# A delta-rule kernel: output moved into the next turn, one 32-row block by transpose, another order in a turn's second part

**Trace summary.** One profiled execution on the slowest core, in us unless ns is written; L12 is line 12 of the kernel. 1 busy time (PEld: TensorE's weight loads), 2 busy tenths in 40 slices (PEclk: granted clock), 3 DMA queues, 4 the chain that ended last, 5 costly groups with the idle time before them and its releaser, 6 DMA issues.

```text
span 4535.2 us, 93208 instructions
## 1 busy us (share of the span) xinstructions
PE 4091.2 (90%) x32914; PEld 2709.2 (60%) x32914; DVE 3013.7 (66%) x6409; ACT 1967.2 (43%) x4156; POOL 1644.9 (36%) x1479
## 2 busy tenths in 40 slices
PE   5999999999999999579999999989999999989998
PEld 4545555555555555347666767767676677667666
DVE  3555555555555555487777867867677678778677
ACT  2444444444444443244534435444445445444454
POOL 2111111111111111145454645555464556456454
PEclk9999999999999999798898998998998989989999
DMA  2000000000000000111111111111111111111111
GB/s 99 1 15 1 15 1 15 1 15 1 15 1 15 1 15 1 62 30 32 28 32 24 31 33 31 24 45 19 31 38 21 40 24 31 34 31 24 45 19 35
DMA packets 316505, 110.49 MB, mean 24 GB/s; under 512 B 290096, under 2 KB 303664, under 8 KB 315184
## 3 DMA queue, kind: packets, MB, share of 16 engines
q1 hardware_dynamic: 315968, 103.69, 9.7%
HBM read 77.45 MB, written 26.74 MB: 23 GB/s over the span
## 4 chain that ended last, share of the span: by engine, by line
PE 35%; DVE 11%; issue 5%; ACT 4%; POOL 1%; DMA 1%; SPq 1%; DVEq 0%; POOLq 0%; ACTq 0%
PE d_ps L1780 6%; DVE d_acc L1465 4%; PE d_ps L1856 3%; PE d_ps L1979 3%; PE d_ps L1964 3%; PE d_ps L1999 3%; PE d_ps L1818 2%; PE d_ps L1758 2%; PE d_ps L1893 1%; PE d_ps L1835 1%; PE d_ps L1907 1%; PE d_ps L1827 1%; DVE d_pw L1568 1%; PE d_ps L1797 1%; DVE d_AT L1514 1%
## 5 line engine op out<-in xcount | busy, mean ns | idle before, releaser
L229 POOL TENSOR_TENSOR f_qk<-f_m 128x512 f32<-128x512 f32 x128 | 162.8, 1272 | 1463.7 <-DVE f_m L412 1463.7
L1465 DVE SCALAR_TENSOR_TENSOR d_acc<-d_ps,d_cw,d_acc 128x511 f32<-128x511 f32 (+2 forms) x630 | 468.3, 744 | 81.8 <-ACT d_acc L1248 65.9
L1780 PE MATMUL d_ps<-d_xnT,d_wqkv 128*128 128x512 f32 x840 | 478.6, 700 | 0.2 <-DVE d_acc L1465 0.2
L312 ACT ACTIVATE f_pr<-f_sm,f_nb,f_qsc 128x256 f32<-128x256 f32 (+1 forms) x512 | 289.1, 566 | 160.9 <-DVE f_nb L440 159.1
L689 PE MATMUL f_ps<-f_m,f_w 128*128 128x512 f32 (+1 forms) x768 | 338.5, 595 | 22.6 <-DVE f_m L484 22.6
L1248 ACT ACTIVATE d_acc<-d_ps,d_cw 128x512 f32<-128x512 f32 x210 | 162.4, 774 | 396.6 <-PE d_ps L1780 394.7
L1126 POOL TENSOR_TENSOR d_rn<-d_ss,d_mhalf 128x8 f32<-128x8 f32 x137 | 236.5, 1726 | 253.2 <-DVE d_ss L1486 250.6
L434 DVE CUSTOM_DVE_ANT_0 f_sm<-f_ps,f_mask 128x256 f32<-128x256 f32 (+1 forms) x512 | 179.2, 387 | 210.4 <-PE f_ps L604 207.2
L1121 POOL TENSOR_TENSOR d_qk<-d_m 128x512 f32<-128x512 f32 x138 | 174.8, 1266 | 380.2 <-DVE d_m L1476 372.6
L1283 ACT ACTIVATE d_m<-d_qk 128x512 f32<-128x512 f32 x138 | 86.7, 628 | 421.3 <-POOL d_qk L1121 421.3
L689 PEld LDWEIGHTS f_ps<-f_m,f_w 128*128 128x128 f32 (+1 forms) x768 | 134.4, 178 | 222.9 <-issue 187.1
(11 more groups left out here) (210 smaller groups left out, 9694.0 us busy)
## 6 DMA issues: line engine op xcount, KB each, us to landing
d_wqkv<-in_dwqkv SPq DMA_DIRECT2D x36, 768.0 KB, 4.6
blocks_scratch<-d_LT SPq DMA_DIRECT2D x136, 64.0 KB, 2.0
d_T<-inverse_scratch SPq DMA_DIRECT2D x136, 64.0 KB, 2.2
f_xin<-in_x SPq DMA_DIRECT2D x9, 512.0 KB, 4.1
d_xnT<-xnT_scratch SPq DMA_DIRECT2D x9, 512.0 KB, 5.3
d_xnG<-xnT_scratch SPq DMA_DIRECT2D x9, 512.0 KB, 6.6
d_LB<-blocks_scratch SPq DMA_DIRECT2D x68, 64.0 KB, 2.8
inverse_scratch<-d_TB SPq DMA_DIRECT2D x68, 64.0 KB, 5.0
```

What stands on the lines that cost most here:

```text
L312: nc.scalar.activation(pr[:, u % AHEAD, j, k0:], sm[:, u % AHEAD, j, k0:], ACT.Exp, bias=nb[:, u % AHEAD, j:j + 1], scale=qsc[:, 0, w, h:h ...
L1465: V.scalar_tensor_tensor(out=a[:, k:], in0=ps[:, CV_BANK[n], 0:T - k], scalar=cw[:, X, s * CT + t, TAPS - 1 - k:TAPS - k], in1=a[:, k:], o ...
L1780: last = mm(ps[:, CV_BANK[n], :], wqkv[:, X, k, t * P:(t + 1) * P], xnT[:, k, :], start=k == 0, stop=k == KC - 1)
```

**Starting point.**

| what | before |
|---|---|
| median of 3 runs | 4524.77 us (4518.47 to 4541.54) |
| the profiled execution's own time / its span | 4536.98 us / 4535.2 us |
| TensorE busy | 4091.2 us, 90% |
| VectorE busy | 3013.7 us, 66% |
| ScalarE busy | 1967.2 us, 43% |
| GpSimd busy | 1644.9 us, 36% |
| granted TensorE clock, mean of the span | 0.939 of full speed |
| convolution matmul records (L1780) | 840, of 700 ns in the mean |

**Task.**

```
def step(S, inp):                       # _delta_rule, over the tokens, 16 heads of 64
    qt, kt, vt, at, bt = inp
    ot = einsum('bhd,bhde->bhe', qt, S) + D_param * sum(qt * kt) * vt
    kS = einsum('bhd,bhde->bhe', kt, S)
    S_new = at * (S - bt * outer(kt, kS)) + bt * outer(kt, vt)
    return S_new, ot
...
q, k, v = silu(causal_conv(x @ W)), q and k rotated and normalised; alpha, beta from x
on = o * rsqrt(mean(o * o) + EPS) * onorm_w
s = (g * silu(on)).reshape(Bb, Tt, H * DH) @ Wo
...
xn = layernorm(x)                       # x: 8 images of 512 tokens x 256
s = delta_attention(xn)
g = silu(two_layer_local_attention(xn))
return x + s * g
```

**Change tried.** The loop no longer treats groups beyond the last: the turns are written for any subset of the four stages, three of them with a shrinking set close the run, and the loop runs over 7 images. The output of an image moves into the second part of the next image's first turn, its two matmul halves behind the convolutions 0 and 1, its transposes behind convolution 3; `z` gets the place of `gate` and the squares that of `m12`, so that no buffer waits for it. The transposed lower 32-row block, which TensorE computed with 16 products per group into PSUM and VectorE scaled, is now a VectorE transpose of the block in `Rf` that ScalarE has copied. The diagonal copies into T64 go from VectorE to ScalarE. On VectorE the T32 difference comes ahead of convolution 2 and the rotation of chunk 1 behind convolution 5. The plain key and query transposes of chunk 0 go in front of the first `carried` and `solve`.

```diff
 # on VectorE; the other engines likewise
-        tail(2, 2, 0, 1, 0)
-        with dve.Fori(0, B) as b:
-            for s in range(NG):
-                i = b * NG + s
-                tiles(i + 2, (s + 2) % NG, b + (s + 2) // NG, (i, s, b))
-                tail(i + 3, (s + 3) % NG, b + (s + 3) // NG, i + 2, i + 1, (i, s, b))
-                if s == NG - 1:
-                    output(b)
+        def turn(b, step):
+            now, mid, made, conv = (group(b, step + k) for k in range(4))
+            tiles(made, now)
+            tail(conv, made, mid, now)
+        for step in range(-3, 1):
+            turn(0, step)
+        with dve.Fori(0, B - 1) as b:
+            for step in range(1, NG + 1):
+                turn(b, step)
+        for step in range(1, NG):
+            turn(B - 1, step)
+        for m in range(KC):
+            output(B - 1, m)
+        output_end(B - 1)
+    def group(b, k):
+        if isinstance(b, int) and not 0 <= b * NG + k < B * NG:
+            return None
+        return b * NG + k, k % NG, b + k // NG
+    def done(now):
+        return now[2] - 1 if now and now[1] == 0 and late(now[2], 1) else None
 # VectorE, tail
             conv_items(i, s, range(0, 1))
+            output(done(now), 0)
             gates(gated)
             conv_items(i, s, range(1, 2))
+            output(done(now), 1)
             merge16_mid(mid[0])
             substitute(sub[0])
-            conv_items(i, s, range(2, 3))
             merge16_end(mid[0])
+            conv_items(i, s, range(2, 3))
             gates_end(gated)
             conv_items(i, s, range(3, 4))
-            merge32(inv)
+            output_end(done(now))
             substitute_end(sub[0])
             merge32_end(mid[0])
             intake(i, s, bt, 0)
             conv_items(i, s, range(4, 5))
             norms(i, s, bt, 0)
-            intake(i, s, bt, 1)
             conv_items(i, s, range(5, 6))
+            intake(i, s, bt, 1)
 # VectorE, merge32_end
-            dve.wait_ge(t32_ps, 1 + i + 1)
-            V.tensor_scalar(T64[32:64, :, 0:32], ps[32:64, 0, :].rearrange("p (q t) -> p q t", q=NQ), -1.0, None,
-                            ALU.mult).then_inc(t64_rdy, 1)
+            dve.wait_ge(rf_b, 1 + 2 * i + 1)
+            V.transpose(T64[32:64, :, 0:32], Rf[0:32, :, 32:64]).then_inc(b32_rdy, 1)
 # ScalarE, tail, behind g_copies(.., 1)
+        def diagonal64(i):
+            act.wait_ge(b32_rdy, 1 + 3 * i + 1)
+            act.wait_ge(y64_ps, 1 + i)
+            for r in range(2):
+                q = slice(32 * r, 32 * r + 32)
+                A(T64[q, :, q], T32[q, :, :], ACT.Copy).then_inc(t64_rdy, 1)
 # TensorE
-            q2 = slice(32, 64)
-            for m in range(NQ):
-                last = mm(ps[q2, 0, 32 * m:32 * m + 32], R32[q2, m, :], Y32[q2, m, :], start=True, stop=True)
-            last.then_inc(t32_ps, 1)
 ...
+                if made and c == 0:
+                    plain_T(*made, c)
                 if now:
                     carried(*now, c)
 ...
             conv(*conv_g, 0)
+            output(put, now[0], 0)
             merge16(mid[0], mid[1] % 2, 0)
             conv(*conv_g, 1)
+            output(put, now[0], 1)
 ...
             conv(*conv_g, 3)
+            output_T(put)
             merge32(mid[0], mid[1] % 2)
```

More of the change, by code:

```diff
@@ new lines, in _ @@
+        sp.dma_start(flat(xio), io["x"][0, :, :, :]).then_inc(x_in, 16)
+        def turn(b, step):
+            now, mid, sub, conv, load = (group(b, step + k) for k in range(5))
+            if sub:
+                inverse_io(sub[0], sub[1] % 2)
+            if conv and load:
+                conv_weights(load[0], load[1])
+            if now and now[1] == 0 and conv:
+                sp.dma_start(flat(xnT), scratch["xnT"][now[2] + 1, :, :, :]).then_inc(xn_in, 16)
+            if now and now[1] == 2 and conv:
+                sp.wait_ge(g_ps, 1 + val(mid[0], 2, 2))
+                sp.sem_inc(passed, 1)
+                sp.dma_start(flat(xnG), scratch["xnT"][now[2] + 1, :, :, :]).then_inc(xg_in, 16)
+            if done(now) is not None:
+                store(done(now))
+                sp.wait_ge(zT_ps, 1 + 2 * now[2])
+                sp.sem_inc(passed, 1)
+                sp.dma_start(flat(gate), scratch["gate"][now[2], :, :, :]).then_inc(gate_in, 16)
+                sp.wait_ge(out_st, 1 + now[2] * 16)
+                sp.sem_inc(passed, 1)
+                sp.dma_start(flat(xio), io["x"][now[2], :, :, :]).then_inc(x_in, 16)
+            if sub:
+                inverse_back(sub[0])
@@ L1186, in merge32, with tiles @@
             pool.wait_ge(rf_a, 1 + 4 * i + 4)
-        def tiles(i, s, bt, now=None):
+        def tiles(made, now):
             for c in range(NT):
-                prepare_q(i, s, bt, c)
-                if c + 1 < NT:
-                    decay_rhs(i, s, bt, c + 1)
+                if made:
+                    prepare_q(*made, c)
+                    if c + 1 < NT:
+                        decay_rhs(*made, c + 1)
                 if now:
                     recur(*now, c)
[L1196 to L1200, removed]
+                if made:
+                    if c + 1 < NT:
+                        normalise(*made, c + 1)
+                    prepare_k(*made, c)
+                    if c + 2 < NT:
+                        rotate(*made, c + 2)
         def begin(i, s, bt):
@@ L1207, in begin, with turn @@
             rotate(i, s, bt, 1)
[L1209 to L1217, removed]
-                tiles(i + 2, (s + 2) % NG, b + (s + 2) // NG, (i, s, b))
[L1219 to L1222, removed]
+        def turn(b, step):
+            now, mid, made, conv = (group(b, step + k) for k in range(4))
+            tiles(made, now)
+            if now:
+                gate_heads(now[0], now[1])
+                gate_heads_end(now[0], now[1])
+            if mid:
+                merge32(mid[0])
+            if conv:
+                begin(*conv)
+        for step in range(-3, 1):
+            turn(0, step)
+        with pool.Fori(0, B - 1) as b:
+            for step in range(1, NG + 1):
+                turn(b, step)
+        for step in range(1, NG):
+            turn(B - 1, step)
     @block.scalar
@@ L1320, in out_heads_T @@
         def out_heads_T(i, s, bt):
+            if s == 0 and late(bt, 1):
+                act.wait_ge(wo_ps, 1 + KC * bt)
             for k in range(CT):
@@ L1353, in _, with tiles @@
         gates_end(0)
-        def tiles(i, s, bt, now=None):
+        def tiles(made, now):
             for c in range(NT):
-                if c > 0:
-                    decay_exp(i, s, bt, c)
+                if made and c > 0:
+                    decay_exp(*made, c)
                 if now:
                     recur(*now, c)
[L1361 to L1366, removed]
+                if made:
+                    prepare(*made, c)
+                    if c + 2 < NT:
+                        squares(*made, c + 2)
+                    intake(*made, c)
@@ L1368, in tail @@
+        def tail(conv, mid, now):
+            gated = conv[2] if conv and conv[1] == 0 and now else None
             if now:
                 out_squares(*now)
[L1370 to L1377, removed]
+            if conv:
+                i, s, bt = conv
+                first_tap(i, s, 0)
+                first_tap(i, s, 1)
+                silu(i, 0)
+            if gated is not None:
+                gates(gated)
+            if mid:
+                g_copies(mid[0], mid[1], 0)
+            if conv:
+                silu(i, 1)
@@ L1378, in tail @@
             if now:
                 out_heads(now[0], now[1])
[L1380 to L1389, removed]
+            if conv:
+                first_tap(i, s, 2)
+            if gated is not None:
+                gates_end(gated)
+            if conv:
+                first_tap(i, s, 3)
+                silu(i, 2)
@@ L1390, in tail @@
+            if mid:
+                merge32(mid[0])
+            if conv:
+                silu(i, 3)
+            if mid:
+                g_copies(mid[0], mid[1], 1)
+                diagonal64(mid[0])
             if now:
                 out_heads_T(*now)
[L1392 to L1409, removed]
-        act.wait_ge(init1, 1 + 5)
[L1411 to L1416, removed]
+            if mid:
+                merge32_end(mid[0])
@@ new lines, in tail, with turn @@
+            if conv:
+                first_tap(i, s, 4)
+                squares(i, s, bt, 0)
+            if mid:
+                merge64(mid[0])
+            if conv:
+                silu(i, 4)
+                first_tap(i, s, 5)
+            if mid:
+                merge64_end(mid[0])
+            if conv:
+                silu(i, 5)
+                decay_exp(i, s, bt, 0)
+                squares(i, s, bt, 1)
+        def turn(b, step):
+            now, mid, made, conv = (group(b, step + k) for k in range(4))
+            tiles(made, now)
+            tail(conv, mid, now)
@@ L1419, in _ @@
```

(199 more changed lines are left out.)

200 lines of the change are left out of this document (65 added, 135 removed).

**Outcome.** New time over old: 0.9956, so close to no change.

The changed kernel takes 4514.06 us in the median of 20 runs (4503.15 to 4537.17), the kernel before in the same comparison 4531.14 us (20 runs, 4518.17 to 4563.15): ratio 0.9956, 95% interval 0.9938 to 0.9973. That is 17 us less, where 180 less had been forecast. The two profiled executions have spans of 4535.2 and 4518.7 us, 16.5 apart.

A forecast was written before the change was run, and what follows sets the result against it. The prediction took the in-order lists of TensorE and VectorE, waiting for each other, to bound each turn. Savings of 80 (closing turns), 58 (each turn) and 42 us (output) made 4525 minus 180, about 4345 us, range 4285 to 4415.

The forecast's parts named there:

- TensorE and VectorE wait for each other, so a turn ends when both lists are through: Delta phase: TensorE busy about 94% of an ordinary turn, VectorE 85%; each runs its list in order.
- The new order frees about 2 us in 29 turns, 58 less: Each turn: TensorE's waits and transposed-block products and VectorE's diagonal copies shrink or go, about 2 us in 29 turns, 58 less.
- the two terms for the turns and the outputs: Delta phase: 58 us less from the new order in 29 turns, and 42 less from covering the output's latency.
- The output behind the convolutions covers 6 us in seven images, 42 less: Output: its matmuls cost TensorE 13.99 us anywhere, but latency around them can be covered, 6 us for seven images, 42 less.
- The closing turns return 80 us: Last three turns and closing output: without preparation nothing reads, 159 us in place of 238.8, so 80 less.
- The other side: Delta phase: VectorE falls behind, turns grow 4 us (116 in all), drain returns only 60, giving 4580 us; slower 0.03.

**Why the prediction was wrong.**

The forecast was 4345 us. The measured outcome, 4514 us for 4531, is the balance of a gain of the forecast kind and of a loss in TensorE's clock, and the main cause of the shortfall is one of the reorderings: on VectorE the rotation of chunk 1 was moved behind convolution 5. With that pair of calls put back and everything else of the change kept, the kernel took 4366.6 us, 147 us less and inside the forecast range of 4285 to 4415; moved alone in the kernel before, it made that 4712.2 us, 175 more than the 4537.1 of the same comparison. The chain, by the traces of one turn: VectorE makes the rotation's products ahead of the scaled keys of chunk 0, and TensorE waits 0.78 us for those keys, behind waits of 0.20 and 0.64 us; the granted clock falls from 2.4 to 1.2 GHz there. GpSimd, which ends the rotation ahead of the scaled queries of chunk 0, sits idle for 2.56 us, and TensorE waits 1.00 us for those queries, already at half clock. The clock stays there for some 17 us, and so it goes at the head of 22 of 28 turns. That it is the waits, and not the dense second part, is shown by filling them with nine useless matmuls: half clock in the 28 turns fell from 570.0 to 174.1 us, an ordinary turn from 71.4 to 66.4 us and the kernel to 4411.4. Which of the waits weighs most is not shown by a run of its own. The traces speak for the one for the queries: with the rotation moved alone in the kernel before, all 21 turns with that wait had 17.1 us at half clock, and in the kernel before, where TensorE waits 1.50 to 1.76 us once and not for the queries, 18 of 21 had 3.4.

The second loss lies at the end. The last three turns have less and less to do, TensorE waits between small pieces, and it runs at a granted clock of 0.67, 0.53 and 0.62. They took 210.0 us, 27.3 less than before. With spare matmuls in their waits they took 179.4 us. With both losses treated the kernel took 4335.2 us.

- "TensorE and VectorE wait for each other, so a turn ends when both lists are through": right as far as it went. It left out GpSimd, which was busy for 41.9 us of a 71.4 us turn and yet set the start of the scaled queries, and it had no term for the clock.
- "The new order frees about 2 us in 29 turns, 58 less": this is the step that failed, by its sign. It priced what the new order removes, and put at nothing the waits that the order makes and what they do to the clock. What it named is gone (the 1.15 us for the T32 difference, the 1.08 us of products for the transposed block, the 1.27 us of copies on VectorE) or smaller (0.64 us for the last convolution, from 1.43), but half clock in 28 turns rose from 385.7 to 570.0 us, and these turns with their seven outputs grew from 2188.1 to 2209.1 us. With the rotation put back they took 2072.4, 116 less, where the two terms for the turns and the outputs had said 100.
- "The output behind the convolutions covers 6 us in seven images, 42 less": not measured by itself. Its matmuls do run without a wait (7.03 us for each half, right between their neighbours), and it is part of the 116. Not all of the latency is covered: the turn behind the output, which opens a pass of the loop, begins with a wait of 5.9 to 7.0 us (38.6 us in six turns) that the trace puts down to no engine. In the kernel before, where a pass opens right behind the output, that wait was 3.2 to 3.7 us (23.6 in seven).
- "The closing turns return 80 us": right in kind, since the surplus work is gone, and mis-sized. The three turns were sized at 57, 42 and 60 us with nothing in the sum for the clock; they took 73.4, 68.1 and 68.4. Thinner work left gaps, and the gaps took the clock. With the rotation back and the waits filled they took 174.4 us, 63 less than before.
- The other side, VectorE falling behind by 4 us a turn, did not come about: it was busy 1539.5 us in the 28 turns, 93 less than before. What came was a slower TensorE, for which the forecast had no price. Yet rows ahead of it showed that the clock moves: 0.88 in the turn with the gates, against 0.97 in the one of 67.0 us.

The 4345 us forecast and the 4335.2 of the kernel with both losses treated lie close, but in part by luck, as that kernel has spare matmuls that the forecast did not have and the terms differ: the turns and outputs gave 118 us there where 100 had been put, the closing turns 63 where 80 had been, and the start of the phase 16 that no term named (2109.8 to 2093.6 us at the first solve of the second turn).

The Trainium skill, page "TensorE: Matmul & The Clock Gate", section "A second HAM failure mode: psum-queue depth-cycling", tells of a kernel whose frequent short idles between groups of matmuls made the clock go to and fro. This trace agrees: waits of 0.20 to 1.00 us at a turn's head came with 17 us at half clock. The same page of the Trainium skill, in the section "What's actually happening", has it that the slow state is the default and activity releases it. The closing turns agree: with spare matmuls in the waits the middle one went from a granted clock of 0.53 to 0.87. At a turn's head the release came late: behind the wait for the queries TensorE was busy for 15.26 us without a break, and the clock stood at half all the while.

**What to carry to other kernels.**

Where TensorE bounds, look at the granted clock of each stretch before trusting a sum of durations, and price a reorder by the waits it creates on every engine, also on the idle ones: an engine that is free for two fifths of the time can still be late at the one place where TensorE needs it. Keep operands that TensorE needs at the head of a stage ahead of work for later on each engine's list, and do not count removed work as removed time in a drain (the closing turns, with ever fewer stages), whose thin turns ran at a clock of 0.53 to 0.67 here. A few spare matmuls in the waits are a cheap test of whether the clock is the cause.

**What the runs showed of the hardware that was not expected.**

- More work made it faster: nine useless matmuls in each turn took 103 us off the kernel (4514.1 to 4411.4).
- The sum of the waits does not tell the clock. With the rotation put back the waits in the first 18 us of an ordinary turn were 0.20, 0.71, 0.77, 0.86 and 1.33 us, 3.9 in all, and the whole turn ran at full clock; in the changed kernel a turn with 2.6 us of waits close together at the head ran 17 us at half.
- A short wait inside a half-clock stretch goes with a long stretch. In the kernel before, a wait of 1.50 us ahead of the solve was followed by 3.42 us at half clock; with the rotation moved in that kernel, the same wait of 1.50 us, with another of 0.87 us for the queries behind it, was followed by 17.06 us. Behind that second wait TensorE worked without a gap and the clock stayed down; what decides when it returns, no run here shows.
- At half clock TensorE still counted as 95% busy (16.19 of 17.06 us), so the busy time in a profile can rise while work is removed.
